# The adapter's down projection computed from x ahead of the attention mixing, with the division and the identity put into the probabilities

**Profiler page.** One profiled execution on the slowest core, in us unless ns is written; L12 is line 12 of the kernel. 1 busy time (PEld: TensorE's weight loads), 2 busy tenths in 40 slices (PEclk: granted clock), 3 DMA queues, 4 the chain that ended last, 5 costly groups with the idle time before them and its releaser, 6 DMA issues.

```text
span 928.2 us, 18778 instructions
## 1 busy us (share of the span) xinstructions
PE 887.6 (96%) x5624; PEld 799.2 (86%) x5624; DVE 692.9 (75%) x1514; ACT 406.3 (44%) x824; POOL 226.6 (24%) x226
## 2 busy tenths in 40 slices
PE   5198899999999999999999999999999999999998
PEld 3087799999989999999999999999999999999987
DVE  5879868779586876958687696877769687776833
ACT  3455454434445443444544345354534535353321
POOL 2727222131312213131221303122120312212110
PEclk8679999999999999999999999999999999999999
DMA  7927425244352533524252343426335342623100
GB/s 221 316 69 207 129 81 161 89 114 146 85 158 75 157 96 105 156 85 157 69 164 93 100 156 92 147 73 167 94 93 161 96 140 80 158 96 93 59 19 23
DMA packets 139144, 110.92 MB, mean 120 GB/s; under 512 B 13556, under 2 KB 114548, under 8 KB 139124
## 3 DMA queue, kind: packets, MB, share of 16 engines
q1 hardware_dynamic: 139124, 110.69, 40.8%
HBM read 102.26 MB, written 8.39 MB: 119 GB/s over the span
## 4 chain that ended last, share of the span: by engine, by line
PE 89%; DVE 4%; issue 2%; SPq 2%; DMA 1%; POOL 1%; ACT 1%; DVEq 0%; POOLq 0%
PE h_ps L808 38%; PE acc L825 36%; PE small L902 3%; PE sc L860 2%; PE turn L833 2%; PE wide L842 1%; PE wide L840 1%; PE wide L844 1%; PE wide L923 1%; PE wide L921 1%; PE wide L833 1%; PE sc L875 1%; DMA w2e_raw<-in_we 1%; DVE w_lo L626 1%; DMA w2e_raw<-in_ub 1%
## 5 line engine op out<-in xcount | busy, mean ns | idle before, releaser
L500 ACT ACTIVATE h_ps<-h_ps,cols 128x256 f32<-128x256 f32 x256 | 114.7, 448 | 430.0 <-PE h_ps L808 429.8
L687 DVE CAST h_hi<-h_ps 128x256 fp32r<-128x256 f32 x256 | 108.6, 424 | 183.9 <-ACT h_ps L500 178.6
L825 PE MATMUL acc<-w2e_hi,h_hi 128*128 128x512 f32 x512 | 212.5, 415 | 0.1
L825 PE MATMUL acc<-w2e_lo,h_hi 128*128 128x512 f32 x512 | 201.3, 393 | 0.0
L825 PE MATMUL acc<-w2e_hi,h_lo 128*128 128x512 f32 x512 | 200.7, 392 | 0.0
L808 PEld LDWEIGHTS h_ps<-x3T_hi,w_hi 128*128 128x128 f32 x1024 | 156.7, 190 | 21.1 <-DVE w_lo L626 1.1
L808 PE MATMUL h_ps<-x3T_lo,w_hi 128*128 128x256 f32 x1024 | 165.3, 284 | 0.0
L808 PE MATMUL h_ps<-x3T_hi,w_lo 128*128 128x256 f32 x1024 | 165.1, 284 | 0.0
L808 PE MATMUL h_ps<-x3T_hi,w_hi 128*128 128x256 f32 x1024 | 164.3, 283 | 0.8 <-DVE w_lo L626 0.8
L808 PEld LDWEIGHTS h_ps<-x3T_lo,w_hi 128*128 128x128 f32 x1024 | 141.8, 192 | 0.0
L808 PEld LDWEIGHTS h_ps<-x3T_hi,w_lo 128*128 128x128 f32 x1024 | 141.6, 192 | 0.0
(11 more groups left out here) (135 smaller groups left out, 1132.0 us busy)
## 6 DMA issues: line engine op xcount, KB each, us to landing
w2e_raw<-in_we SPq DMA_DIRECT2D x256, 128.0 KB, 2.4
xt<-in_x SPq DMA_DIRECT2D x16, 512.0 KB, 3.5
out_x<-res SPq DMA_DIRECT2D x32, 256.0 KB, 2.1
ub_sb<-in_ub SPq DMA_DIRECT2D x31, 256.0 KB, 4.0
lnb_sb<-in_lnb SPq DMA_DIRECT2D x31, 256.0 KB, 5.4
dw_sb<-in_dw SPq DMA_DIRECT2D x31, 256.0 KB, 3.4
uw_sb<-in_uw SPq DMA_DIRECT2D x31, 256.0 KB, 4.9
lng_sb<-in_lng SPq DMA_DIRECT2D x31, 256.0 KB, 3.9
```

What stands on the lines that cost most here:

```text
L500: act.activation(h_slot(t), h_slot(t), ACT.Gelu, bias=b1_sb[:, t:t + 1]).then_inc(gelu_made, 1)
L687: dve.tensor_copy(h_hi[:, t % 2, :], h_slot(t)).then_inc(h_hi_made, 1)
L825: last = pe.matmul(acc[j][:, :], v[:, t % 2, j * P:(j + 1) * P], w[:, t, cols], start=(t == 0 and i == 0), stop=(t == HC - 1 and i == 2))
```

**Timings so far.**

| | before |
|---|---|
| time, median of 3 runs | 929.03 us (927.98 to 930.13) |
| span of the profiled execution (its own time) | 928.2 us |
| PE busy | 887.6 us (96%) |
| DVE busy | 692.9 us (75%) |
| ACT busy | 406.3 us (44%) |
| POOL busy | 226.6 us (24%) |
| chain that ended last, share of PE | 89% |
| HBM | 119 GB/s over the span |

**Task.**

```python
# stage 0: attention mixing over the 128 tokens of a sequence
s = tanh(x @ W1 + b1) @ v                       # one score per token
p = softmax(where(mask, s[None, :], -1e30))     # 128 x 128
x1 = x + (p @ x) / cnt[:, None]
# stage 1: adapter
z = relu(x1 @ down_w[e] + down_b[e])            # 512 -> 128
y = x1 + z @ up_w[e] + up_b[e]                  # 128 -> 512
x2 = x1 + layernorm(y) * ln_g[e] + ln_b[e]
# stage 2: stencil along both axes and y*(1-y), weighted per sequence; x3 = x2 + du_dt
# stage 3: MLP
h = gelu(x3 @ W1 + b1)                          # 512 -> 2048
out = x3 + concat(h @ W2 + b2, h @ We[i] + be[i])   # 2048 -> 384 and 2048 -> 128
```

**Modification.** The down projection is no longer made from x1. Since x1 = A x with A = p / (sum * cnt) + identity, `x1 @ down_w` is A (x down_w). VectorE puts the division and the identity into `prob` (slot `soft`), TensorE makes u = x down_w straight from the transposed x that is loaded anyway (slot `u`), and, with A transposed, z = one product of u and A (slot `z`). The pooled product with A gives x1 itself, which ScalarE copies from PSUM to `xt` where VectorE had multiplied and added before. The transposes of x1 and their copies are gone. The slots of the front are placed anew, the low part of xT moves into a shared scratch tile, and the order of some loads changes. The computation's result is the same in exact arithmetic.

```diff
-STEADY = dict(pen=0, hid=0, score=1, split_x=(3, 5), pt=(3, 5), pool=(4, 6), turn=(5, 7), down=(6, 8),
-              up=(7, 9), norm=(8, 10), x2=(9, 11), hi2=(10, 12), lo2=(11, 13), lap=(12, 14), split_xT=15,
-              load_bias=(5, 9), load_down=(6, 8), load_up=(6, 9), load_gain=(8, 11), load_xT=9, load_x=13)
-OPENING = dict(pen=0, hid=0, score=1, split_x=(0, 1), pt=(1, 3), pool=(1, 5), turn=(4, 7), down=(6, 7),
-               up=(6, 10), norm=(10, 11), x2=(11, 11), hi2=(11, 13), lo2=(13, 13), lap=(14, 15),
+STEADY = dict(pen=0, hid=0, score=1, split_x=(1, 3), soft=2, u=(2, 5), pt=(3, 6), pool=(4, 7), z=(4, 7), up=(5, 8),
+              norm=(6, 9), x2=(7, 10), hi2=(8, 11), lo2=(9, 12), lap=(10, 13), split_xT=15,
+              load_bias=(5, 9), load_down=(3, 7), load_up=(5, 8), load_gain=(7, 10), load_xT=9, load_x=13)
+OPENING = dict(pen=0, hid=0, score=1, split_x=(0, 1), soft=1, u=(1, 2), pt=(2, 4), pool=(3, 5), z=(3, 5), up=(4, 6),
+               norm=(10, 11), x2=(11, 11), hi2=(11, 13), lo2=(13, 13), lap=(14, 15),
...
-        shapes = dict(w1=[P, DC, HID], w2e=[P, HC, W2C], l0_w1=[P, DC, P], xT=[P, DC * TOK])
+        shapes = dict(w1=[P, DC, HID], w2e=[P, HC, W2C], l0_w1=[P, DC, P])
         with ExitStack() as loaded:
-            w1_raw, w2e_raw, l0_w1_raw, xT_raw = (loaded.enter_context(nc.sbuf_tensor(f"{n}_raw", shape, F32))
+            w1_raw, w2e_raw, l0_w1_raw = (loaded.enter_context(nc.sbuf_tensor(f"{n}_raw", shape, F32))
                                                   for n, shape in shapes.items())
-        w1_lo, w2e_lo, l0_w1_lo, xT_lo = (sb(f"{n}_lo", shape, F32R) for n, shape in shapes.items())
+        w1_lo, w2e_lo, l0_w1_lo = (sb(f"{n}_lo", shape, F32R) for n, shape in shapes.items())
         w1_hi, w2e_hi, l0_w1_hi = (sb(f"{n}_hi", shapes[n], F32R) for n in ("w1", "w2e", "l0_w1"))
+        xT_raw = sb("xT_raw", [P, DC * TOK])
...
-        x1T_v = xT_raw[:, :].rearrange("p (j c n) -> p j c n", j=2, c=DC)
-        xT_hi = scratch[0][:, :].rearrange("p (c n) -> p c n", c=DC)
+        xT_hi, xT_lo = (a[:, :].rearrange("p (c n) -> p c n", c=DC) for a in scratch)
...
             def load_xT(s):
-                need(sp, down_done, 2 * s)
+                need(sp, u_done, 2 * s)
                 sp.dma_start(xT_v, xT[:, bass.ds(s * TOK, TOK)].rearrange("(c p) n -> p c n", p=P)).then_inc(xT_in, 16)
 
             def load_x(s):
@@ -251,8 +250,9 @@
                 sp.dma_start(xt[:, :, :], x[bass.ds(2 * s, 2)].rearrange("j p n -> p j n")).then_inc(x_in, 16)
 
             def load_down(e, j, k):
-                need(sp, z_made, 0 if isinstance(k, int) and k == 1 else k)
+                need(sp, u_done, 0 if isinstance(k, int) and k == 1 else k)
                 sp.dma_start(adapter(k)[0], dw[bass.ds(e, 1)].rearrange("a (c p) n -> p (a c) n", p=P)).then_inc(dw_in[j], 16)
+                need(sp, z_made, k - 1)
...
+            load_down(e_first, 0, 0)
             load_biases(e_first, 0, 0)
-            load_down(e_first, 0, 0)
...
+                        if t == at["u"][j]:
+
+                            need(act, u_done, k + 1)
+                            need(act, sc_done, s + 1)
+                            act.copy(th[:, j * P:(j + 1) * P], turn[:, 0, :]).then_inc(u_copied, 1)
                         if t == at["pt"][j]:
 
-                            if j == 0:
-                                need(act, up_done, k)
-                            else:
-                                need(act, pool_done, k)
                             need(act, pT_done, k + 1)
-                            act.copy(side_hi[:, :], small[:, 0, :]).then_inc(side_hi_made, 1)
-                        if t == at["turn"][j]:
-                            need(act, x1T_done, k + 1)
-                            act.copy(x1T_v[:, j, :, :], turn[:, :, :]).then_inc(x1T_made, 1)
-                        if t == at["down"][j]:
+                            act.copy(prob[:, j, :], small[:, :]).then_inc(at_made, 1)
+                            need(act, up_done, k)
+                            act.copy(side_hi[:, :], small[:, :]).then_inc(side_hi_made, 1)
+                        if t == at["z"][j]:
 
                             need(act, uw_in[j], 16 * (s + 1))
                             need(act, pool_done, k + 1)
@@ -535,13 +536,12 @@
 
                             need(act, down_done, k + 1)
                             need(act, dw_in[j], 32 * (s + 1))
-                            act.activation(small[:, 1, :], small[:, 1, :], ACT.Relu, bias=db_sb[:, j:j + 1]).then_inc(z_made, 1)
+                            act.activation(sc[:, 0, 0:P], sc[:, 0, 0:P], ACT.Relu, bias=db_sb[:, j:j + 1]).then_inc(z_made, 1)
                             need(act, z_made, k + 1)
-                            if j == 0:
-                                need(act, pool_done, k + 2)
-                            else:
-                                need(act, up_done, k)
-                            act.copy(side_hi[:, :], small[:, 1, :]).then_inc(side_hi_made, 1)
+                            act.copy(side_hi[:, :], sc[:, 0, 0:P]).then_inc(side_hi_made, 1)
+
+                            need(act, wide_lo_made[j], 3 * s + 1)
+                            act.copy(xt[:, j, :], wide_of(j, mlp)).then_inc(x1_made, 1)
...
+                    if front and t == at["soft"]:
+                        need(dve, exp_made, 2 * s + 2)
+                        dve.tensor_tensor(den[:, :], esum[:, :], cnt[:, bass.ds(2 * s, 2)], ALU.mult).then_inc(den_made, 1)
+                        need(dve, den_made, s + 1)
+                        need(dve, soft_made, 2 * s)
+                        dve.reciprocal(rden[:, :], den[:, :]).then_inc(rden_made, 1)
+                        need(dve, rden_made, s + 1)
+                        for j in range(2):
+                            dve.scalar_tensor_tensor(prob[:, j, :], prob[:, j, :], rden[:, j:j + 1], ident[:, :],
+                                                     ALU.mult, ALU.add).then_inc(soft_made, 1)
+                        if not mlp:
+                            setup_stencil()
                     for j in range(2 if front else 0):
                         k = 2 * s + j
                         if t == at["split_x"][j]:
                             split_wide_lo(xt[:, j, :], j, 3 * s)
                         if t == at["pt"][j]:
-                            split_side_lo(small[:, 0, :], 4 * s + j)
-                            if j == 0:
-                                need(dve, exp_made, 2 * s + 2)
-                                need(dve, x1_made, 2 * s)
-                                dve.tensor_tensor(den[:, :], esum[:, :], cnt[:, bass.ds(2 * s, 2)], ALU.mult).then_inc(den_made, 1)
-                                need(dve, den_made, s + 1)
-                                dve.reciprocal(rden[:, :], den[:, :]).then_inc(rden_made, 1)
-                                if not mlp:
-                                    setup_stencil()
-                        if t == at["pool"][j]:
-                            need(dve, pool_done, k + 1)
-                            need(dve, rden_made, s + 1)
-                            need(dve, wide_lo_made[j], 3 * s + 1)
-                            dve.scalar_tensor_tensor(xt[:, j, :], wide_of(j, mlp), rden[:, j:j + 1], xt[:, j, :],
-                                                     ALU.mult, ALU.add).then_inc(x1_made, 1)
-                        if t == at["down"][j]:
+                            split_side_lo(small[:, :], 4 * s + 2 * j)
+                        if t == at["z"][j]:
                             split_wide_lo(adapter(k)[1], j, 3 * s + 1)
-                            split_side_lo(small[:, 1, :], 4 * s + 2 + j)
+                            split_side_lo(sc[:, 0, 0:P], 4 * s + 2 * j + 1)
...
+                    if t == at["u"][j]:
+                        need(pe, dw_in[j], 32 * (s + 1))
+                        need(pe, xT_in, 16 * s)
+                        need(pe, u_copied, k)
+                        need(pe, x3T_lo_made, 2 * s)
+                        for c in range(DC):
+                            last = pe.matmul(turn[:, 0, :], xT_v[:, c, j * P:(j + 1) * P], adapter(k)[0][:, c, :],
+                                             start=(c == 0), stop=(c == DC - 1))
+                        last.then_inc(u_done, 1)
                     if t == at["pt"][j]:
                         if not mlp:
                             pe.wait_ge(masks_made, MASK_OPS)
-                        need(pe, exp_made, k + 1)
-                        need(pe, side_lo_made, 4 * s + j)
-                        pe.transpose(small[:, 0, :], prob[:, j, :], ident[:, :]).then_inc(pT_done, 1)
+                        need(pe, soft_made, k + 1)
+                        need(pe, side_lo_made, 4 * s + 2 * j - 1)
+                        need(pe, at_made, k)
+                        pe.transpose(small[:, :], prob[:, j, :], ident[:, :]).then_inc(pT_done, 1)
```

(75 more changed lines are left out.)

**Effect.** New time over old: 1.0253, so slower.

The changed kernel takes 952.68 us (median of 4 runs, 952.03 to 953.03) against 929.05 us of the kernel before beside it: ratio 1.0253, 95% interval 1.0239 to 1.0268. It is 23.6 us slower.

A forecast was written before the change was run, and what follows sets the result against it. The prediction took TensorE, busy all of the time between 110 and 872 us, to bound the kernel. It summed 929.0 - 6.6 + 1.5 - 1.5 = 922.4 us, between 918.5 and 927.5, with chance 0.81 for faster by over 0.2%.

The forecast's parts named there:

- TensorE bounds the full steps: Between 110 and 872 us: TensorE busy 762.00 of 762.00 us, so only its own work or a new wait moves the time.
- The step's work falls by 0.44 us: TensorE in full steps: four transposes (0.44 us) go, z adds 0.22 us; net 0.22 us less per sequence, 6.6 us for thirty.
- A new wait for ScalarE's copy of x1: Full steps: the up product overwrites PSUM that ScalarE must first copy as x1; 0.1 us a step, 1.5 us in all.
- the strongest way to the slower side: Full steps: x1 copy late by 0.5 us for both sequences, 15 us of waits, time 937 us; chance of slower 0.11.
- It isn't the limit in the steady part: Steady part: VectorE loses a 512-column operation, gains two small ones and is not the limit; no time was allowed for this.
- The opening, allowed with 1.5 us less: Opening: VectorE and DMA are busy; the first layer norm comes earlier but the weight splits still follow; 1.5 us less.

**Why the prediction was wrong.**

The prediction said 922.4 us, 6.6 us less than before, and the changed kernel took 952.68 us, 23.6 us more. The main cause is where the change put the pieces, not what it computes. Three placements make TensorE wait: the new product with the second adapter's weights early in the opening, the split of x between two table loads of ScalarE, and x2 of the second sequence in a slot where VectorE's split of expert weights then runs beside GpSimd. With all three remedied and the new computation kept the kernel took 926.28 us (ratio to before 0.9966). Remedied one at a time they gave 7.4 us, 7.2 us and 11.7 us; executions of one kernel lie up to 3.4 us apart, and by the profiles the first is nearer 5 us.

- **TensorE bounds the full steps, so its own work or a new wait moves the time.** Right. It was busy in 762 of 762 us before; each wait that the change brought showed in the step's length at once.
- **The step's work falls by 0.44 us (a net 0.22 us for each of 30 sequences, 6.6 us).** Right in mechanism and nearly in size. The new product z took 0.22 us and u the same 0.89 us as the old product. With the three placements remedied a step took 54.07 us against 54.42 us before, 0.35 us less. In the kernel as changed it took 55.17 us.
- **A new wait for ScalarE's copy of x1, allowed with 1.5 us, and named as the strongest way to the slower side with 15 us.** Wrong place in the full steps. I took the copy to wait for VectorE's split of the up weights in the same slot; in the program it waits for the split of x, made slots before. Between 300 and 800 us TensorE never waited for that copy; in the opening it did, 1.4 us for each sequence. Other waits came in the full steps, 14 x 1.19 = 16.7 us above the step that was forecast; that this is near the 15 us is chance.
- **"It isn't the limit in the steady part", said of VectorE.** This is the step that failed most. Its busy share, 76% before and 78% after, says nothing of one slot. The change moved x2 of the second sequence from slot 11 to slot 10, an even one, in which VectorE also splits expert weights. GpSimd starts its sum of neighbours the moment x2 is there, and the split beside it took 1.53 us instead of 0.69 us. That made the low part of h late and held TensorE once per step. With GpSimd's sum made to wait for the split, and nothing else changed, a step fell by 0.59 us, the first full step by 4.5 us, and the kernel took 940.94 us. The count of VectorE's operations was the same, so it was the two engines side by side, in slots with no slack. Both are needed: two more splits of every such step took 1.53 to 1.55 us beside GpSimd, before and after this remedy, and TensorE waited for neither. The prediction had VectorE lose one operation of 512 columns and gain two small ones; a step loses two, of 0.74 us each, and gains two of 0.35 us, so it is not this exchange that made VectorE late. The Trainium skill, page "SBUF — State Buffer", section "SBUF: two separate sides", says that a VectorE operation with two SBUF inputs and a GpSimd operation that reads SBUF lock each other out for a whole instruction; this trace agrees, with 1.53 and 2.02 us for an operation that took 0.69 us alone. The subtraction for h_lo, which has one input in PSUM, took its usual 0.42 us beside the same GpSimd operation, in the kernel where GpSimd waits.
- **Nothing was said of the earlier split of x.** The change moved it to slot 1, where ScalarE loads the table for exp and, behind exp, the one for gelu. The split's 0.60 us came between them; the next gelu started 1.67 us after its input was ready, VectorE's division of A came after that, and TensorE stood at the transpose of A: 0.57 us per step with the slow restart. With the split one slot later alone a step fell by 0.49 us and the kernel took 945.52 us. The division is the new link that made this chain matter: before, of the softmax the transpose needed exp alone. The Trainium skill, page "ScalarE: Activation LUTs", section "What ACT_TABLE_LOAD costs", gives about 1283 ns for the load; the trace agrees with 1.28 us.
- **The opening, allowed with 1.5 us less because the first layer norm comes earlier.** It became 9.1 us longer, and this step failed too. The new product of x with the second sequence's adapter weights stands in TensorE's queue ahead of the first sequence's pooled product, and its weights with their bias are there at 21.7 us, no earlier than before the change (20.9 us). TensorE stood there for 7.9 us with all of the first front behind it. The first sequence's layer norm started at 29.3 us, where it had started at 21.3 us. With that product moved behind the first sequence's work (and the second sequence's transpose and pooled product one slot earlier), the first MLP product came 6.4 us earlier and the kernel took 945.32 us. Even then this layer norm started at 22.7 us, so the gain was not there to be had: ScalarE's copy of x1 stands behind its copy of the up weights, which land at 18.1 us, and TensorE waited 2.3 us for it. That is the wait for the copy of x1 that I had placed in the full steps. I had looked at which engines were busy in the opening, and not at what each entry of TensorE's queue needs from a DMA.

What stays open: in the kernel with all three remedied the opening is still 2.1 us longer than before the change. Its trace points at the up weights: VectorE had made x1 of the first sequence at 14.0 us without them, and ScalarE now copies it at 19.1 us behind them; no run changed this alone. A step's gain is 0.09 us short of the 0.44 us, and this is no wait, as TensorE was busy for 758 of 758 us. That this kernel is faster than before comes from 14 x 0.35 = 4.9 us in the full steps 1 to 14 and 0.9 us in the first full one, less the 2.1 us, which is 3.7 us by the profiles and 3.1 us by the medians. The first full step's part comes with the wait put on GpSimd, which the kernel before doesn't have.

**What to carry to other kernels.**

An operation that is computed earlier also asks for its operands earlier: for each entry that moves up in an in-order queue, ask when its data lands and what stands behind it. Where one engine has no idle time, check the others slot by slot against the slot's length, with the work that is already there (table loads, splits of every second slot), and not by their busy share. And look at what GpSimd does at that moment: an operation that it starts as soon as VectorE's result is there runs beside VectorE's next one, which may then take more than twice its time. Whether that costs anything depends on the slack of the slot it falls in.

**What the runs showed of the hardware.**

- VectorE's 512-column subtraction with two SBUF inputs took 0.69 us alone, 1.53 to 1.56 us when it started 0.03 to 0.05 us after a GpSimd operation of 1.04 us, and 2.02 us when it started 0.5 us after one of 1.98 us. In each case it ended about 0.55 us after GpSimd's operation did. The order decides: in 28 cases in the full steps 1 to 14 of the changed kernel VectorE's subtraction started first and GpSimd's operation within it, and the subtraction took 0.69 us. Putting GpSimd's sum of neighbours right behind the subtraction cost it nothing in duration (1.04 us in both).
- In the first full step TensorE stood still for 3.4 us, from 111.0 to 114.4 us. Its granted clock was 1.00 before, 0.84 between 114 and 116 us, 0.54 between 116 and 119 us (near 1.2 GHz, the lower of its two levels) and 1.00 from 119 us on. A group of four products of `h_ps` took 1.05 us instead of 0.64 us, so the wait cost more than its own length. Windows of the changed kernel:

```profile
111.00:114.00 3.00, 0.01 (x1) 0.00 (x0) 2.96 (x4) 1.09 (x3) 1.91 (x1) 1.00 0.00 0
114.00:116.00 2.00, 1.60 (x6) 1.33 (x7) 1.97 (x5) 0.00 (x0) 0.00 (x0) 0.84 0.00 0
116.00:119.00 3.00, 3.00 (x15) 2.90 (x14) 0.85 (x2) 0.00 (x0) 0.00 (x0) 0.54 0.33 87
119.00:124.00 5.00, 5.00 (x31) 4.40 (x31) 3.44 (x7) 1.43 (x3) 0.00 (x0) 1.00 0.31 108
```

- A short wait cost TensorE more than its length, at a granted clock of 1.00: behind the 0.21 us in which it stood ahead of the transpose of A, that transpose took 0.19 us longer in the chain and the next six products 0.17 us longer, 0.57 us in all, and with the wait gone a step was 0.49 us shorter.
